# Routing and the shared FFN of a one-core transformer block, written out as one stage

## The edit

Routing and the shared FFN become one stage without loops: 8 blocks of 10 steps, of which the first 5 are a gate and an up product, the sixth the rest of both, and the last 4 the products down. Four tiles are normalised, turned and scored first; the other 28 are turned and scored between the products of the first two blocks, two tiles in a step of the first kind and one in the others. A tile is now scored with its own `h_all` as the weights and the 16 gate columns moving, so that the scores come out with tokens on the partitions, and the former turning back of the scores is gone. The ranking is cut into pieces that VectorE does one by one after its share of the steps 18 to 28. GpSimd then normalises each tile a second time from `x2` rather than copying it from a kept array. The first weights of the shared FFN are loaded in the last attention block, into room that the attention's own weights had; the weights and rows of expert 0 are loaded before the stage ends. The arithmetic of the products and the number of matmuls in them are the same.

```diff
--- before.py
+++ after.py
+            def load_shared(s):
+                FT, FR = FS // P, FS % P
+                for m, w in enumerate((sw_gate, sw_up)):
+                    if s < KC:
+                        sp.dma_start(w_in[:, s, m * FT * P:(m + 1) * FT * P], w.rearrange("(p k) n -> p k n", p=P)[:, s, 0:FT * P]).then_inc(win_loaded, 16)
+                    else:
+                        at = 2 * FT * P + m * FR
+                        sp.dma_start(w_in[:, :, at:at + FR], w.rearrange("(p k) n -> p k n", p=P)[:, :, FT * P:FS]).then_inc(win_loaded, 16)
+                if last and s <= KC:
+                    load_shared(s)
...
+def load_expert(sp, e, wg, wu, wd, in_loaded, down_loaded, w_gate, w_up, w_down):
+    FR = FI - (ET - 1) * P
+    sp.dma_start(wg[:, :, :], w_gate.rearrange("e (p k) n -> e p k n", p=P)[e]).then_inc(in_loaded, 16)
+    sp.dma_start(wu[:, :, :], w_up.rearrange("e (p k) n -> e p k n", p=P)[e]).then_inc(in_loaded, 16)
+    sp.dma_start(wd[:, 0:ET - 1, :], w_down[:, 0:(ET - 1) * P, :].rearrange("e (k p) n -> e p k n", p=P)[e]).then_inc(down_loaded, 16)
+    sp.dma_start(wd[0:FR, ET - 1, :], w_down[e, (ET - 1) * P:FI, :]).then_inc(down_loaded, 16)
+def ffn_phase(nc, sem, kept, gate_w, x2, w_in, win_loaded, sw_down, out, xg, first, w_gate, w_up, w_down):
+    FT, FR = FS // P, FS % P
...
+    HEAD_TILES = TPB
+    STEPS = FT + 1 + TPB
+    def tiles_of(q):
+        b, s = divmod(q, STEPS)
+        at = HEAD_TILES + b * (STEPS + FT) + (2 * s if s < FT else FT + s)
+        return range(min(at, NT), min(at + (2 if s < FT else 1), NT))
+    SCORED = next(q for q in range(NB * STEPS) if not tiles_of(q))
+    FIND_MAX, CHOOSE, COUNT, PLACE, GIVE = SCORED, SCORED + 5, SCORED + 6, SCORED + 9, SCORED + 10
+    RANK = {SCORED + 1: (1, 4), SCORED + 2: (4, 8), SCORED + 3: (8, 12), SCORED + 4: (12, NE)}
+    BEFORE = {SCORED + 7: (0, 16), SCORED + 8: (16, NT - 1)}
...
+        ps_g = [ps(f"ps_g{n}", [P, BLK]) for n in range(2)]
+        ps_u = [ps(f"ps_u{n}", [P, BLK]) for n in range(2)]
+        ps_d = [ps(f"ps_d{n}", [P, D]) for n in range(2)]
+        ps_t = ps("ps_x2t", [P, D])
+        ps_l = ps("ps_l", [P, NT, NE])
...
+            for t in range(4):
+                sp.dma_start(x_ring[t][:, :], x2_tiles[t]).then_inc(ring_loaded[t], 16)
+            sp.dma_start(w_dn[:, 0:FT, :], sw_down[0:FT * P, :].rearrange("(k p) n -> p k n", p=P)).then_inc(w_loaded, 16)
+            sp.dma_start(w_dn[0:FR, FT, :], sw_down[FT * P:FS, :]).then_inc(w_loaded, 16)
+            for t in range(4, NT):
+                sp.wait_ge(xn_ready, t - 3)
+                sp.dma_start(x_ring[t % 4][:, :], x2_tiles[t]).then_inc(ring_loaded[t % 4], 16)
+            for t in range(NT):
+                if t < 4:
+                    sp.wait_ge(xn_ready, NT - 3 + t)
+                else:
+                    sp.wait_ge(send_rows, t - 3)
+                sp.dma_start(x_ring[t % 4][:, :], x2_tiles[t]).then_inc(ring_loaded[t % 4], 16)
+            load_expert(sp, 0, first.wg, first.wu, first.wd, first.in_loaded, first.down_loaded, w_gate, w_up, w_down)
+            for n in range(SENDS):
+                sp.wait_ge(sent[n], 16 * TOPK * NT // SENDS)
+            sp.dma_start(first.rows[:, :, :], xg.rearrange("(e s p) d -> e p s d", e=NE, p=P)[0]).then_inc(first.rows_loaded, 16)
             for n in range(2):
+                sp.wait_ge(b_stored[n], 16 * NT // 2)
+                sp.wait_ge(x_loaded[n], 16 * NT // 2)
...
+            def stage(t):
+                n = t % SENDS
+                pool.wait_ge(ring_loaded[t % 4], 16 * (NT // 4 + t // 4 + 1))
+                if t >= SENDS:
+                    pool.wait_ge(sent[n], 16 * TOPK * (t // SENDS))
+                pool.tensor_scalar(send[n][:, 0:D], x_ring[t % 4][:, :], kept.inv[:, 0, t:t + 1], kept.inv[:, 1, t:t + 1],
+                                   ALU.subtract, ALU.mult).then_inc(send_rows, 1)
...
+            pool.wait_ge(tiles_known, 1)
+            pool.wait_ge(slots_given, 1)
+            stage(0)
+            for t in range(NT):
+                pool.wait_ge(send_rows, t + 1)
+                pool.wait_ge(send_ready, 3 * t + 3)
+                if t + 1 < NT:
+                    stage(t + 1)
+                n = t % SENDS
+                for m in range(TOPK):
+                    pool.indirect_dma_start(out=xg, out_offset=bass.IndirectOffsetOnAxis(ap=send_to[n][:, m:m + 1], axis=0),
+                                            in_=send[n][:, :], in_offset=None, bounds_check=last_slot,
+                                            oob_is_err=False).then_inc(sent[n], 16)
...
+            def modulate(t):
+                act.wait_ge(xn_t, t + 1)
+                for k in range(KC):
+                    last = act.activation(h_all[:, k, t * P:(t + 1) * P], head_bank(t)[:, k * P:(k + 1) * P], ACT.Identity,
+                                          bias=kept.mod_cols[:, 2, k:k + 1], scale=kept.mod_cols[:, 3, k:k + 1])
+                last.then_inc(h_ready, 1)
+            def store_tile(t):
+                act.wait_ge(b_ready, t + 1)
+                act.dma_start(out_tiles[t], b_out[t % 2][:, :]).then_inc(b_stored[t % 2], 16)
+                if t + 2 < NT:
+                    act.dma_start(x_in[t % 2][:, :], x2_tiles[t + 2]).then_inc(x_loaded[t % 2], 16)
+            for n in range(2):
+                act.dma_start(x_in[n][:, :], x2_tiles[n]).then_inc(x_loaded[n], 16)
             act.wait_ge(var_ready, 1)
             act.activation(kept.inv[:, 3, :], kept.inv[:, 2, :], ACT.Sqrt).then_inc(std_ready, 1)
+            for t in range(HEAD_TILES):
+                modulate(t)
+            for b in range(NB):
+                for s in range(STEPS):
+                    q = b * STEPS + s
+                    if s <= FT:
+                        t, M = b * (FT + 1) + s, P if s < FT else FR
+                        act.wait_ge(g_done, t + 1)
+                        if t >= 2:
+                            act.wait_ge(mid_ready, t - 1)
+                        act.activation(sig[s % 2][0:M, :], ps_g[s % 2][0:M, :], ACT.Sigmoid).then_inc(sig_ready, 1)
+                    if s > FT + 1:
+                        store_tile(b * TPB + s - FT - 2)
+                    elif s == 0 and b:
+                        store_tile(b * TPB - 1)
+                    for t in tiles_of(q):
+                        modulate(t)
+                    if q == FIND_MAX:
+                        act.wait_ge(shifted, 1)
+                        act.activation(scores[:, :, :], logits[:, :, :], ACT.Exp).then_inc(exp_ready, 1)
+            store_tile(NT - 1)
...
+            def turn_tile(t):
+                pe.wait_ge(xn_ready, t + 1)
+                if t < HEAD_TILES:
+                    if t >= 2:
+                        pe.wait_ge(h_ready, t - 1)
+                else:
+                    pe.wait_ge(h_ready, t)
+                for k in range(KC):
+                    last = pe.transpose(head_bank(t)[:, k * P:(k + 1) * P], xn[t % 4][:, k::KC], kept.ident[:, :])
+                last.then_inc(xn_t, 1)
+            def score(t):
+                pe.wait_ge(h_ready, t + 1)
+                for k in range(KC):
+                    last = pe.matmul(ps_l[:, t, :], h_all[:, k, t * P:(t + 1) * P], gate_t[:, k, :], start=(k == 0), stop=(k == KC - 1))
+                last.then_inc(l_done, 1)
+            def hidden(bank, b, at, done):
+                for k in range(KC):
+                    last = pe.matmul(bank[:, :], w_in[:, k, at:at + P], h_all[:, k, b * BLK:(b + 1) * BLK],
+                                     start=(k == 0), stop=(k == KC - 1))
+                last.then_inc(done, 1)
             pe.wait_ge(gate_loaded, 16)
             for k in range(KC):
+                last = pe.transpose(ps_d[1][:, k * NE:(k + 1) * NE], gate_rows[:, k::KC], kept.ident[0:NE, 0:NE])
             last.then_inc(gate_turned, 1)
+            for t in range(HEAD_TILES):
+                turn_tile(t)
             pe.wait_ge(gate_ready, 1)
+            for t in range(HEAD_TILES - 1):
+                score(t)
+            pe.wait_ge(h_ready, HEAD_TILES)
+            pe.wait_ge(win_loaded, 16 * 2 * (KC + 1))
+            for b in range(NB):
+                for s in range(STEPS):
+                    q = b * STEPS + s
+                    tiles = list(tiles_of(q))
+                    if s <= FT:
+                        n = s % 2
+                        if s >= 2:
+                            pe.wait_ge(mid_ready, b * (FT + 1) + s - 1)
+                        if s < FT:
+                            hidden(ps_g[n], b, s * P, g_done)
+                            if tiles:
+                                turn_tile(tiles[0])
+                                score(tiles[0] - 1)
+                            hidden(ps_u[n], b, (FT + s) * P, u_done)
+                            tiles = tiles[1:]
+                        else:
+                            hidden(ps_g[n], b, 2 * FT * P, g_done)
+                    else:
```

(185 more changed lines are left out.)

263 lines of the change are left out of this document (57 added, 206 removed).

## The computation

```python
h = _layernorm(x, axis=-1) * (1 + cb) + sb
# routing
scores = softmax(h @ gate_w.T, axis=-1)
topk_w, topk_i = top_k(scores, 4)
topk_w = topk_w / (topk_w.sum(-1, keepdims=True) + 1e-20)
# each expert takes its first 256 tokens, in token order; buf holds their numbers, wbuf their weights
xg = xpad[buf]
eout = einsum('eci,eih->ech', silu(einsum('ech,ehi->eci', xg, w_gate)) * einsum('ech,ehi->eci', xg, w_up), w_down) * wbuf[..., None]
y = zeros((T + 1, h), x.dtype).at[buf.reshape(-1)].add(eout.reshape(-1, h))[:T]
# shared FFN
shared = silu(h @ sw_gate) * (h @ sw_up) @ sw_down
x = x + gb * (y + shared)
```

## The kernel as it stood

| what | us |
|---|---|
| median of 3 runs | 4751.12 |
| lowest of them | 4749.62 |
| the profiled execution, its own time | 4746.4 |
| its span in the profile | 4744.7 |
| TensorE busy in the span | 4521.3 (95%) |
| VectorE busy | 3173.3 (67%) |
| ScalarE busy | 2399.2 (51%) |
| GpSimd busy | 3345.3 (71%) |

### Its profile

The page is one execution under the profiler, slowest core; times in us unless marked ns, Lnnn a source line. Parts: engine busy times, 40 slices in busy tenths (PEclk is TensorE's granted clock), DMA queues, the critical chain, the costliest instruction groups (busy, mean ns, idle before and its releaser), DMA issues. The chain is left out here.

```text
span 4744.7 us, 79438 instructions
## 1 busy us (share of the span) xinstructions
PE 4521.3 (95%) x23064; PEld 2709.0 (57%) x23064; DVE 3173.3 (67%) x5606; ACT 2399.2 (51%) x4818; POOL 3345.3 (71%) x1734
## 2 busy tenths in 40 slices
PE   6879999999999999999999999999999858999898
PEld 4546666665666666656666666566666423333476
DVE  4468887788788878877887888788778453222122
ACT  1326666666666656656666666566666540000111
POOL 1339998898889889988988898899889706600011
PEclk9979999999999999999999999999999979999999
DMA  4221111100010001001000100010010033111464
GB/s 156 79 80 41 44 42 28 37 22 22 20 41 22 21 21 40 22 22 37 21 22 20 41 22 22 19 40 23 20 37 23 15 104 108 36 35 35 164 191 100
DMA packets 194158, 224.85 MB, mean 47 GB/s; under 512 B 100221, under 2 KB 100221, under 8 KB 193216
## 3 DMA queue, kind: packets, MB, share of 16 engines
q1 hardware_dynamic: 177296, 195.10, 13.8%
q0 software_dynamic: 14848, 17.12, 1.6%
q10 hardware_dynamic: 1584, 7.47, 0.4%
HBM read 124.31 MB, written 86.07 MB: 44 GB/s over the span
## 5 line engine op out<-in xcount | busy, mean ns | idle before, releaser
L587 POOL TENSOR_TENSOR pool_sum<-pool_sum,probs 128x1024 f32<-128x1024 f32 x1152 | 2755.8, 2392 | 245.3 <-ACT probs L635 152.9
L740 DVE TENSOR_REDUCE chunk_max<-ps_max 128x1 f32<-128x512 f32 x4096 | 2508.2, 681 | 577.4 <-PE ps_max L649 576.3
L635 ACT ACTIVATE probs<-ps_s 128x512 f32<-128x512 f32 x4096 | 2066.4, 624 | 603.8 <-PE ps_s L656 603.5
L656 PE MATMUL ps_s<-q_ext,k_ext 98*128 98x512 f32 x4096 | 1706.8, 417 | 17.3 <-issue 15.9
L649 PE MATMUL ps_max<-k_ext,q_ext 96*128 96x512 f32 x4096 | 1649.1, 405 | 14.4 <-DVE chunk_max L740 9.5
L649 PEld LDWEIGHTS ps_max<-k_ext,q_ext 96*128 96x128 f32 x4096 | 1267.5, 309 | 169.5 <-DVE chunk_max L740 27.8
L656 PEld LDWEIGHTS ps_s<-q_ext,k_ext 98*128 98x128 f32 x4096 | 777.4, 190 | 472.9 <-issue 450.7
L664 PE MATMUL ps_acc<-probs,v_ext 128*32 128x512 f32 x8192 | 990.7, 601 | 1.0 <-ACT probs L635 1.0
L664 PEld LDWEIGHTS ps_acc<-probs,v_ext 128*32 128x32 f32 x8192 | 214.5, 109 | 441.3 <-issue 440.0
L587 POOL TENSOR_TENSOR pool_sum<-probs 128x1024 f32<-128x1024 f32 x128 | 304.2, 2377 | 177.6 <-ACT probs L635 177.3
L677 PE MATMUL ps_s<-probs,v_ext 128*32 128x512 f32 x2560 | 351.3, 592 | 0.7 <-POOL pool_sum L587 0.7
(11 more groups left out here) (173 smaller groups left out, 2516.8 us busy)
## 6 DMA issues: line engine op xcount, KB each, us to landing
acc_parts<-acc_copy SPq DMA_DIRECT2D x512, 64.0 KB, 2.0
q_ext<-q_part SPq DMA_DIRECT2D x384, 64.0 KB, 1.9
q_part<-early SPq DMA_DIRECT2D x16, 1024.0 KB, 5.6
wg<-in_L_ffn_w_gate_dram SPq DMA_DIRECT2D x16, 704.0 KB, 5.3
wu<-in_L_ffn_w_up_dram SPq DMA_DIRECT2D x16, 704.0 KB, 7.7
x_row<-x SPq DMA_DIRECT2D x34, 256.0 KB, 2.6
xg<-blank SPq DMA_DIRECT2D x16, 529.0 KB, 3.2
slot_rows<-xg SPq DMA_DIRECT2D x16, 529.0 KB, 3.9
```

Of the source, the lines that this page charges most:

```text
L587: pool.tensor_tensor(pool_sum[n][:, :], before[:, :], probs[i][:, :], ALU.add).then_inc(pool_step, 1)
L635: act.activation(probs[j][:, m * BLK:(m + 1) * BLK], ps_s[:, place_of(kt, first), :], ACT.Exp, scale=SCALE).then_inc(exp_done, 1)
L656: pe.matmul(ps_s[:, place_of(kt, first), :], k_ext[:, kt * P:(kt + 1) * P], q_ext[v][:, :], start=True, stop=True).then_inc(s_done, 1)
L740: ve.tensor_reduce(chunk_max[n][:, i // CHUNKS, i % CHUNKS:i % CHUNKS + 1], ps_max[:, i % 4, :], AX.X, ALU.max).then_inc(max_done, 1)
```

## Timing with the edit

New time over old: 0.9775, so faster.

The changed kernel takes 4642.88 us (median; 4640.51 to 4644.99), against 4751.66 us for the kernel before on the same chip. The ratio is 0.9775, with a 95% interval of 0.9759 to 0.9790: 2.2% faster, 107 us by the ratio. One of the four executions of the kernel before took 9082.75 us, and the ratio leaves it out.

What follows compares the result with a forecast made beforehand. TensorE was taken to bound the shared FFN. Gains of 32 us ahead of it, 15 for hidden rows, 10 for expert 0 and 3 for the clock, less 4 of stalls, made 56 us: 4695 us expected, range 4667 to 4724.

Steps and rivals of the forecast that it cites:

- Route work ahead of the products: Before the shared FFN: a routing stage of about 132 us goes, a head of about 25 us comes back.
- 28 tiles between the products: Between FFN products: each tile costs 0.9 us to turn plus 1.8 us to score, 75 us for 28.
- a gain of over 2%: Whole kernel: faster by over 2% needs scores at half the forecast price and no stall at all; chance 0.12.
- The clock: Around 3930, where the products began before: the half clock is avoided, worth some 3 us.
- Waits for the last hidden row: Inside the FFN: 17.7 us of waits mostly go as products down wait row by row, 15 us won.
- Stalls from ranking pieces and the single bank: Shared FFN: ranking pieces and the two counting products may stall TensorE for about 4 us.
- The strongest case against: First three blocks: single bank and ranking pieces hold TensorE every step, about 4800 us; slower by over 2%, chance 0.04.
- Expert 0's rows: Before the expert stage: the 11.0 us wait for expert 0's rows goes, 10 us won.
- The scatter sets nothing: From near the third block's end: the scatter, about 190 us before, finishes some 100 us before the stage does.

## Looking back

### Why the prediction was wrong

It had said that the kernel would go from 4751 to 4695 us, by 56 us, or 1.2%. It went to 4643 us, by 107 us. The direction was right and so was the mechanism, that TensorE's path gets shorter when tiles and ranking go beside the products. The sum was half of the real one, mainly because its term for the tiles was twice too large.

**Main cause of the measured outcome.** TensorE sets the end of this part, and work moved from a stage in which TensorE waited for other engines into its stream of wide products. Before, it did nothing for 23.7 and 18.1 us of the ranking, and 32 tiles took 75.6 us; after, there is no such wait, and 28 of the tiles cost 1.37 us each between products at the full clock. Four parts carry the whole win, each measured by putting it back alone: the ranking beside the products 46.5 us, the turning and scoring of 28 tiles between them 30.5 us, the row-by-row wait of the products down 24.3 us, and expert 0 loaded ahead 3.8 us (differences of the stage from attention to the experts, in one trace each). With all four put back the kernel took 4753.49 us, 1.0007 times the kernel before (0.9998 to 1.0017). The turning and scoring has its 30.5 us against tiles ahead of the products with the new scores, at a granted clock of 0.50 and 2.45 us a tile. The old stage needed 2.4 us a tile at 0.91, so the new scores alone bring nothing as long as they stand ahead.

**Route work ahead of the products, 132 us to go and 25 us to come back: right, a little short.** The time from the end of attention to the first product fell from 133.6 to 20.4 us, by 113 us where 107 were forecast. TensorE had waited 23.7 us in one go for VectorE's ranking and 18.1 us at the border after it. The nearly empty 12 us ahead of the first turn, which I had put down to the inverse deviations, are theirs only from 3805.9 to 3809.1; the rest is the border of the stages and a wait for `x2`. From the end of attention to the first turn it takes 12.4 us before and 10.4 after.

**28 tiles between the products at 2.7 us, 75 us: this step failed.** A tile was priced at 0.9 us for its turns and 1.8 us for its score. The turns take 0.47 us and the score 0.81, and with a product behind them that is 0.08 us longer a tile costs 1.37 us, 38 us in all. This is 37 of the 48 us missed (103.9 us between the two traces, 56 forecast). I had taken 0.21 to 0.24 us a pass. The 0.21 us is the length of one weight load; loads follow each other faster than that, since the next begins while the last is still under way. The row of the kernel before that has the 0.21 us shows it already: 128 loads of 212 ns are 27.1 us one behind the other, and it has 18.9 us busy. After the change the timeline shows it by starts: eight passes of a score in 0.81 us. With each score done twice, eight more passes cost 0.90 us a tile, 0.11 us each, so that this is the price of a pass, with or without a product ahead. The 0.24 us is the pace of expert matmuls with 256 columns moving, which the columns set and not the load: at the full clock eight of their passes start 1.73 us apart, 0.216 us each, half of the 0.429 us of a pass with 512 columns. The Trainium skill, "TensorE: Matmul & The Clock Gate", section "LDWEIGHTS (loading the stationary operand)", gives a load as its columns over 1.2, which for 128 columns makes an estimate of 107 ns; by that rule 12 passes are 1.28 us. The trace between products agrees in the spacing, 1.28 us for 12 passes, and not in the length shown for one load, 190 to 203 ns; at a granted clock of 0.50 it does not agree, as 12 passes took 2.45 us there. The forecast gave 12% to a gain of over 2%, on the condition of scores at half the price and no stall; both came true.

**The clock.** I had priced it at 3 us around the first products. It nearly doubles the price of a tile where it is low: with all tiles turned and scored ahead of the first product, TensorE was busy for 60 us on end at a granted clock of 0.50 and a tile took 2.45 us, almost twice 1.28. So my 2.7 us was by luck near the price in a stretch of turns and scores alone, and false for tiles between wide products. The Trainium skill, "TensorE: Matmul & The Clock Gate", section "Part 4: PE-mode transpose", says that the full clock does not engage for transposes, which do not count as busy in the same way; the trace agrees for this mix of a third transposes and two thirds scores with 16 columns, and it cannot tell the two kinds apart. The 3 us that I had credited for a clock kept up did not come at the first product: its eight passes took 6.3 us after, as against 5.7 before.

**Waits for the last hidden row, 15 us: too small.** The waits of 17.7 us went in full, and half of them had a tail. With the full wait put back alone, four of the six blocks with a gap of 2.2 us ran their 48 passes down in 23.90 instead of 22.2 us, with a granted clock of 0.72 around the start of these four and of 1.00 around that of the other two. In the kernel before, four of eight blocks are like this, at 23.93 us with 0.72 to 0.77, against 22.23 us with 1.00. Two of them:

```profile
4037.77 22.23 PE L1218 MATMUL ps_d<-sw_dn,mid 128*128 128x512 f32 x48 [2.21 <-DVE mid L1242]
4100.18 23.93 PE L1218 MATMUL ps_d<-sw_dn,mid 128*128 128x512 f32 x48 [2.21 <-DVE mid L1242]
```

Undone alone, this part cost 24.3 us. Why the clock falls behind some of these gaps and not behind others of the same length stays open.

**Stalls from ranking pieces and the single bank, 4 us: 1.7 us, and no wait.** From 3822 to 4344 the profile shows no wait of TensorE; the two counting products take 1.7 us of its time. The strongest case against, in which these stalls would have made the kernel slower, did not arise: one step of margin was enough for VectorE's pieces, the longest of which took 6.7 us (twelve operations, from 4040.7 to 4047.3).

**Expert 0's rows, 10 us: 6.9 us.** The wait of 11.0 us became 4.1 us at the border of the stages, which no load takes away. Loading late alone cost 3.8 us in the trace; the rest fits the moment at which the rows are asked for, 7.0 us after the last product in the kernel before and 4.1 us with the load put back late, and was not tested by itself.

**The scatter sets nothing: right.** GpSimd issued it from 4052.9 to 4292.4, and the last product ended at 4344.4. The margin was about 50 us, half of what was forecast: it took 240 us rather than the 190 of before, and the second normalising at 2.08 us a tile, where the copy took 0.65 us, makes up about 46 of these 50 us (an estimate, 32 times the difference).

### What to carry to other kernels

Price a run of short matmuls by the starts in the timeline, not by the lengths of weight loads, and at the clock that is granted where the work will run: turns and scores cost 1.37 us a tile between wide products and 2.45 us among themselves. In this kernel, work of narrow matmuls was cheapest in pieces between wide ones, and ranking on VectorE cost TensorE no wait there in pieces of up to 6.7 us. A short wait that comes back in every block can cost more than its own length when the clock falls behind it (24.3 us for 15.3 us of recorded waits), so count the tail too.

### What the runs showed of the hardware

- TensorE at work is not the same as TensorE at the full clock: 60.00 of 60.00 us busy with 128x128 loads and 16 or 128 columns moving, at a granted clock of 0.50 throughout. Between products of 512 columns the same passes ran at 1.00.
- A gap of 2.2 us before the products down was followed by 1.7 us of loss in four of eight blocks of the kernel before and in four of six with the full wait put back, and by none in the others; the granted clock around the start was 0.72 to 0.77 in the first and 1.00 in the others.
- GpSimd's normalising of a 128x512 fp32 tile takes 2.08 us, where VectorE takes 0.54 us for the same operation and GpSimd's copy of such a tile took about 0.65 us before. GpSimd's timeline of the kernel after:

```profile
4058.03 2.08 POOL L1015 TENSOR_SCALAR send<-x_ring,inv 128x512 f32<-128x512 f32 x1
4060.07 0.18 POOL L1017 COPY send<-token 128x1 int32<-128x1 int32 x1
```
